# Reloads of keys and values issued by Pool instead of SyncE in a masked attention layer

## The chip, the cores and the metric

The kernel runs on one core of one Trainium2 chip. The metric is the device time of one execution in microseconds, the median of several runs. The profile is of one execution of the kernel before.

## The reference, cut to what matters

One layer of a graph network with 4096 nodes, 256 features and 8 heads of 32. The adjacency matrix, with ones added on the diagonal, masks the scores of every head.

```python
mask = adj.astype(float32) + eye(n)
q = (h @ Wq.T + bq).reshape(n, 8, 32)      # k and v in the same way
scores = einsum('nhd,mhd->hnm', q, k) / sqrt(32)
scores = where(mask[None] == 0, -1e9, scores)
ctx = einsum('hnm,mhd->nhd', softmax(scores), v).reshape(n, 256)
h1 = layer_norm(h + ctx @ Wo.T + bo)
return layer_norm(h1 + relu(h1 @ W1.T + b1) @ W2.T + b2)
```

## The kernel before, in words

Three stages follow one another. The first projects queries, keys and values. The second, by far the longest, is the attention. The third does the output projection, the two norms and the feed-forward part. The change lies in the second.

The 8 heads are worked on in two groups of four, since the keys and values of four heads fill the memory that they have (`k_stack[h]` and `v_sb`, one region per head h of the group). In each group the 4096 rows are taken in 32 tiles of 128 rows, and the tiles two by two, as a pair. A pair and a head make a unit: 4 units per pair, 64 per group, 128 in all. Tiles are numbered on through both groups, so tiles 32 to 63 and units 64 to 127 are the second group's. Tile 32 is row block 0 again.

In a unit TensorE scores the pair's queries against the head's keys (L551), VectorE adds the mask and finds the maxima (L691), ScalarE takes the exponentials (L663), TensorE turns them (L575), ScalarE and VectorE copy them out of the accumulators (L650, L716), and TensorE weighs the values with them (L595), whose result VectorE copies (L737). The units are interleaved by an order written out by hand: while unit v is turned and weighed, unit v+1 is scored. The first two scores of unit v+2 come just before the weighing of unit v. There are no barriers within the stage; every engine goes through its own list and waits on counting semaphores.

The mask of a tile is made by Pool in `convert_tile` (L113 to L139) from the integers of the adjacency matrix: the diagonal block first (L120, L123), then eight parts of 512 columns (L131), then the diagonal block is copied in (L137) and `mask_ready` counts up by one (L139). The parts come through two buffers, the diagonal block through one. VectorE waits for the masks of both tiles of a pair at the pair's first score (L688).

SP, the sync engine, brings the data. `load_tile` (L464) waits until the pair before last has been scored, issues four loads of queries (L110), waits until the tile before has been converted, issues the diagonal block (L471) and then eight parts (L474), each when a buffer is free. `store_pair` (L477) stores the rows of a pair that is done. All of SP's loads go through one DMA queue.

At the change of groups four heads of keys and values are replaced. `load_k(h)` (L451) waits for the last score of the first group's unit of head h, 60 + h, and issues four loads of 512 KB (32 partitions with a row of 16 KB each). `load_v(h)` (L459) waits until that unit has been weighed and issues one load of 512 KB. TensorE waits for `k_in[h]` before it scores unit 64 + h (L544), and for `v_in[h]` before it weighs it (L589). In the kernel before, SP issues these reloads between its tiles:

```python
load_tile(PAIRED * pair)          # pair == TURN: tile 32;  TURN + 1: tile 34
if pair == TURN: load_k(0)
if pair == TURN + 1: load_v(2); load_v(3)
load_tile(PAIRED * pair + 1)      # tile 33; tile 35
if pair == TURN: load_k(1)
store_pair(pair - 2)
if pair == TURN: load_v(0); load_k(2); load_v(1); load_k(3)
```

Pool's list in this stage is the conversion of tiles 2 to 63 and nothing else. In the first stage Pool converts tiles 0 and 1 and issues their loads itself (L205, L213), while SP issues the projections' loads and stores.

Of the kernel before, what the change touches and what calls it, by code (L numbers as in the profile page):

```python
# [5 lines left out]
def build_gnn_layer(nc, x, x_cols_dram, adj, Wq, bq, Wk, bk, Wv, bv, Wo, bo, W1, b1, W2, b2,  # L6
                    ln1_g, ln1_b, ln2_g, ln2_b, out):
    fp32, fp32r, bf16, i32 = (mybir.dt.float32, mybir.dt.float32r, mybir.dt.bfloat16, mybir.dt.int32)
    ALU, ACT, AX = mybir.AluOpType, mybir.ActivationFunctionType, mybir.AxisListType
    ds = bass.ds  # L10
# [5 lines left out]
    HEADS, DK = 8, 32  # L16
    GROUP = P // DK
    GROUPS = HEADS // GROUP
    STACK = 4
    K_HALF = (0, 1, 0, 1)  # L20
# [3 lines left out]
    TILES = N // P  # L24
    SUB = BANK // P
    BLOCKS = N // BANK
# [6 lines left out]
    PAIRED = 2  # L33
    EARLY = 2 * PAIRED
    WIDE = 2 * BANK
    PARTS = N // WIDE
    PASSES = PAIRED * PARTS
    UNITS = TILES * HEADS // PAIRED
    HALF_UNITS = UNITS // GROUPS
    EPS = 1e-5  # L40

    k_halves = nc.dram_tensor("k_halves", (2, D, N), fp32, kind="Internal").ap()
    q_halves = nc.dram_tensor("q_halves", (2, D, N), fp32, kind="Internal").ap()
    v_late = nc.dram_tensor("v_late", (GROUP, P, TILES, DK), fp32, kind="Internal").ap()
# [18 lines left out]
    with whole:  # L63
        sb, bank, sem = allocators(whole)
        ident = sb("ident", [P, P])
        v_sb = sb("v_sb", [P, GROUP, TILES, DK])
# [16 lines left out]
        k_stack = [sb(f"k_stack{h}", [P, N], fp32r) for h in range(GROUP)]  # L83
# [19 lines left out]
        halves_stored = [sem(f"halves_stored{i}") for i in range(2)]  # L103
        direct_stored = sem("direct_stored")
        v_stored = sem("v_stored")
# [7 lines left out]
        def convert_tile(pool, t, after_part=None):  # L113

            tg, buf, pair, side = t % TILES, t % EARLY, t // PAIRED, t % PAIRED
            diag, part, before = (early_diag_in, early_adj_in, 0) if after_part else (diag_in, adj_in, PAIRED)
            pool.wait_ge(diag, 16 * (t - before) + 16)
            if t > 0:
                pool.wait_ge(mask_ready, t)
            nc.gpsimd.tensor_scalar(mask_diag[:, :], adj_diag[:, :], 0.0, MASKED, ALU.is_equal,  # L120
                                    ALU.mult).then_inc(diag_step, 1)
            pool.wait_ge(diag_step, 3 * t + 1)
            nc.gpsimd.affine_select(out=mask_diag[:, :], in_=mask_diag[:, :], compare_op=ALU.not_equal,  # L123
                                    fill=0.0, base=0, pattern=[[-1, P]],
                                    channel_multiplier=1).then_inc(diag_step, 1)
            for c in range(CONVS):
                pool.wait_ge(part[c % 2], 16 * (CONVS // 2) * (t - before) + 16 * (c // 2) + 16)
                if t >= EARLY:

                    pool.wait_ge(masked, scores_of(GROUP * (pair - 2) + GROUP - 1, c // 2, side))  # L130
                nc.gpsimd.tensor_scalar(mask[buf][:, c * CONV:(c + 1) * CONV], adj_part[c % 2][:, :],  # L131
                                        0.0, MASKED, ALU.is_equal, ALU.mult).then_inc(adj_used, 1)
                if after_part:
                    after_part(c)
            pool.wait_ge(adj_used, CONVS * t + CONVS)
            pool.wait_ge(diag_step, 3 * t + 2)
            nc.gpsimd.tensor_copy(mask[buf][:, ds(tg * P, P)], mask_diag[:, :]).then_inc(diag_step, 1)  # L137
            pool.wait_ge(diag_step, 3 * t + 3)
            pool.sem_inc(mask_ready, 1)  # L139

        def scores_of(u, k, s):

            return PASSES * u + PAIRED * k + s + 1
# [234 lines left out]
        with ExitStack() as stage:  # L378
# [28 lines left out]
            k_in = [sem(f"k_in{h}") for h in range(GROUP)]  # L407
            v_in = [sem(f"v_in{h}") for h in range(GROUP)]
            scored = sem("scored")
# [5 lines left out]
            weighed = sem("weighed")  # L415
# [32 lines left out]

            @block.sync
            def _(sp):  # L450
                def load_k(h):  # L451

                    sp.wait_ge(scored, scores_of(HALF_UNITS - GROUP + h, PARTS - 1, PAIRED - 1))
                    rows = ds((GROUP + h) * DK, DK)
                    for r in range(STACK):
                        sp.dma_start(k_stack[h][r * DK:(r + 1) * DK, :].bitcast(fp32),
                                     k_halves[K_HALF[r], rows, :]).then_inc(k_in[h], 16)

                def load_v(h):  # L459

                    sp.wait_ge(weighed, HALF_UNITS - GROUP + h + 1)
                    sp.dma_start(v_sb[:, h, :, :], v_late[h]).then_inc(v_in[h], 16)

                def load_tile(t):  # L464
                    tg, pair = t % TILES, t // PAIRED
                    if t >= EARLY:

                        sp.wait_ge(scored, scores_of(GROUP * (pair - 2) + GROUP - 1, PARTS - 1, PAIRED - 1))
                        load_q(sp, t // TILES, tg, t % EARLY)
                    sp.wait_ge(mask_ready, t)  # L470
                    sp.dma_start(adj_diag[:, :], adj[ds(tg * P, P), ds(tg * P, P)]).then_inc(diag_in, 16)  # L471
                    for c in range(CONVS):
                        sp.wait_ge(adj_used, CONVS * t + c - 1)
                        sp.dma_start(adj_part[c % 2][:, :],  # L474
                                     adj[ds(tg * P, P), c * CONV:(c + 1) * CONV]).then_inc(adj_in[c % 2], 16)

                def store_pair(pair):  # L477
                    g, row = divmod(pair, TILES // PAIRED)
                    sp.wait_ge(normed, pair + 1)
                    for s in range(PAIRED):  # L480
                        sp.dma_start(ctx_dram[ds((PAIRED * row + s) * P, P), g * P:(g + 1) * P],
                                     ctx_rows[:, s, :, :].rearrange("p h d -> p (h d)")).then_inc(ctx_stored, 16)

                TURN = TILES // PAIRED
                PAIRS_IN_ALL = GROUPS * TURN
                for s in range(PAIRED):
                    load_tile(PAIRED + s)

                for par in range(2):
                    sp.wait_ge(halves_stored[par], 16 * 3 * BLOCKS // 2)  # L490
                sp.wait_ge(v_stored, 16 * BLOCKS)
                for pair in range(2, PAIRS_IN_ALL):

                    load_tile(PAIRED * pair)
                    if pair == TURN:
                        load_k(0)
                    if pair == TURN + 1:
                        load_v(2)
                        load_v(3)
                    load_tile(PAIRED * pair + 1)  # L500
                    if pair == TURN:
                        load_k(1)
                    store_pair(pair - 2)
                    if pair == TURN:
                        load_v(0)
                        load_k(2)
                        load_v(1)
                        load_k(3)

                store_pair(PAIRS_IN_ALL - 2)  # L510
                sp.wait_ge(scored, scores_of(UNITS - GROUP, PARTS - 1, PAIRED - 1))
                sp.dma_start(wo_cols[:, :, :], Wo.rearrange("(c p) n -> p c n", p=P)).then_inc(wts_in, 16)
                sp.dma_start(w1_cols[:, :, :], W1.rearrange("(c p) n -> p c n", p=P)).then_inc(wts_in, 16)
                sp.wait_ge(scored, scores_of(UNITS - GROUP + 1, PARTS - 1, PAIRED - 1))
                sp.dma_start(w2_cols[:, :, :], W2.rearrange("(m p) n -> p m n", p=P)).then_inc(wts_in, 16)

                sp.wait_ge(ctx_stored, 16 * ((GROUPS - 1) * TILES + 2 * SUB))
                for par in range(2):
                    sp.dma_start(ctx_in_sb[par][:, :, :], token_block(ctx_dram, par)).then_inc(ctx_in[par], 16)
                for k, a in row_names.items():  # L520
                    sp.dma_start(rows_of[k][:, :], a.partition_broadcast(P)).then_inc(rows_in, 16)
                sp.wait_ge(scored, scores_of(UNITS - GROUP + 2, PARTS - 1, PAIRED - 1))
                for par in range(2):
                    sp.dma_start(x_in_sb[par][:, :, :], token_block(x, par)).then_inc(xr_in[par], 16)
                with nc.allow_non_contiguous_dma(reason="eight columns of biases"):
                    sp.dma_start(b1_cols[:, :], b1.rearrange("(f p) -> p f", p=P)).then_inc(rows_in, 16)
                store_pair(PAIRS_IN_ALL - 1)
                sp.wait_ge(ctx_stored, 16 * TILES * GROUPS)

            @block.gpsimd  # L530
            def _(pool):
                for t in range(PAIRED, GROUPS * TILES):
                    convert_tile(pool, t)

            @block.tensor
# [542 lines left out]
```

## Time and profile before

| | |
|---|---|
| median of three runs (lowest, highest) | 2358.11 us (2355.88, 2359.44) |
| profiled execution | 2350.95 us, its span 2349.2 us |
| mean granted TensorE clock | 0.989 |
| TensorE busy | 2293.8 us (98%) |
| ScalarE busy | 1898.0 us (81%) |
| VectorE busy | 1815.7 us (77%) |
| Pool busy | 1069.9 us (46%) |
| SP's DMA queue | 161584 packets, 209.66 MB, 31.6% of 16 engines |
| Pool's DMA queue | 1344 packets, 4.33 MB, 0.6% |

Times in the rows are microseconds from the start of the span, and durations microseconds unless marked ns. PE is TensorE's matmul, DVE is VectorE, ACT is ScalarE, POOL is GpSimd; a q behind an engine's name is its sequencer, which issues DMAs and counts semaphores. A row of a timeline ends, in brackets, with the idle time of the engine before it and with what ended it. A DMA's time to landing runs from its issue to the semaphore that says it is there. The first stage ends at about 112 us, the attention at about 2060 us.

### The profile page before, as it was taken

What the parts mean: (1) busy time and instruction counts of PE and PEld (TensorE: products, weight loads), DVE (VectorE), ACT (ScalarE), POOL (GpSimd) and SP (SyncE); (2) the same over time, 40 slices, a digit from 0 to 9 for tenths busy, and PEclk for the clock granted to TensorE, in tenths of its full rate; (3) what the DMA queues carried; (4) which work ended last, traced back from release to release, by engine and by line L of the source; (5) the groups of instructions that cost most, each with busy time, mean ns of one, the idle gap of its engine ahead of it and who ended that gap; (6) DMA issues with size and microseconds to landing.
All of it is one profiled execution on the core that took longest, in us unless ns stands there. A gap on an engine that the chain in (4) does not pass through costs nothing. (4 is left out here: it accounts for less than half of the span.)

```text
span 2349.2 us, 50985 instructions
## 1 busy us (share of the span) xinstructions
PE 2293.8 (98%) x20224; PEld 1791.9 (76%) x20224; DVE 1815.7 (77%) x3636; ACT 1898.0 (81%) x2708; POOL 1069.9 (46%) x728
## 2 busy tenths in 40 slices
PE   8799999999999999999899999999999999989997
PEld 4478888888888888888788888888888888756665
DVE  3388888888888888888788888888888888645454
ACT  2189999999999999999899999999999999922221
POOL 5265555555555555543755555555555553000000
PEclk9889999999999999999999999999999999999999
DMA  9932332233333333347432232232322231301110
GB/s 262 317 89 83 87 85 80 81 85 86 86 87 86 87 87 86 87 112 186 119 90 84 81 87 85 84 87 77 87 85 86 77 88 48 93 21 54 54 36 18
DMA packets 163163, 217.24 MB, mean 92 GB/s; under 512 B 18512, under 2 KB 86864, under 8 KB 162416
## 3 DMA queue, kind: packets, MB, share of 16 engines
q1 hardware_dynamic: 161584, 209.66, 31.6%
q0 software_dynamic: 1344, 4.33, 0.6%
q8 instruction: 163, 2.67, 0.5%
q14 instruction: 72, 0.59, 0.1%
HBM read 182.46 MB, written 23.07 MB: 87 GB/s over the span
## 5 line engine op out<-in xcount | busy, mean ns | idle before, releaser
L691 DVE CUSTOM_DVE_ANT_0 exps<-score_ps,mask 128x1024 f32<-128x1024 f32 x1024 | 1227.7, 1218 | 55.4 <-PE score_ps L551 9.2
L131 POOL TENSOR_SCALAR mask<-adj_part 128x512 bf16<-128x512 int32 x512 | 980.1, 1923 | 273.0 <-DMA adj_part<-in_adj 259.6
L663 ACT ACTIVATE exps<-exps,neg_max 128x2048 f32<-128x2048 f32 x512 | 1021.7, 1998 | 21.3 <-DVE neg_max L702 21.3
L575 PE MATMUL turn_ps<-ident,exps 128*128 128x128 f32 x8192 | 1002.2, 275 | 3.8 <-ACT exps L663 2.3
L575 PEld LDWEIGHTS turn_ps<-ident,exps 128*128 128x128 f32 x8192 | 922.6, 142 | 81.3 <-ACT exps L663 4.1
L650 ACT ACTIVATE turned_sb<-turn_ps 128x512 f32<-128x512 f32 x1536 | 822.6, 598 | 122.3 <-PE turn_ps L575 122.3
L551 PE MATMUL score_ps<-k_stack,q_stack 128*128 128x512 f32 x2048 | 642.9, 426 | 14.6 <-DVE part_max L691 7.6
L595 PE MATMUL ctx_ps<-turned_sb,v_sb 128*32 128x256 f32 x8192 | 468.6, 381 | 0.0
L551 PEld LDWEIGHTS score_ps<-k_stack,q_stack 128*128 128x128 f32 x2048 | 339.4, 191 | 106.1 <-issue 58.8
L595 PEld LDWEIGHTS ctx_ps<-turned_sb,v_sb 128*32 128x32 f32 x8192 | 253.1, 110 | 200.4 <-issue 46.2
L716 DVE COPY turned_sb<-turn_ps 128x512 f32<-128x512 f32 x512 | 353.2, 690 | 40.6 <-PE turn_ps L575 12.0
L120 POOL TENSOR_SCALAR mask_diag<-adj_diag 128x128 bf16<-128x128 int32 x64 | 41.1, 643 | 607.6 <-DMA adj_diag<-in_adj 607.6
L737 DVE COPY ctx_cols<-ctx_ps 128x256 f32<-128x256 f32 x128 | 54.4, 425 | 214.0 <-PE ctx_ps L595 214.0
L903 PE MATMUL down_ps<-w_cols,hidden 128*128 128x256 f32 x512 | 112.0, 379 | 1.6 <-ACT hidden L964 1.6
L892 PE MATMUL up_ps<-h_t,w_cols 128*128 128x512 f32 x256 | 112.0, 595 | 1.5 <-ACT h_t L942 1.5
L903 PEld LDWEIGHTS down_ps<-w_cols,hidden 128*128 128x128 f32 x512 | 97.1, 190 | 16.3 <-ACT hidden L964 3.2
L663 ACT ACTIVATION_READ_ACCUMULATOR exps<-exps,neg_max 128x1 f32 x512 | 99.3, 194 | 0.0
L964 ACT ACTIVATE hidden<-up_ps,b_cols 128x512 f32<-128x512 f32 x64 | 44.0, 687 | 67.7 <-PE up_ps L892 67.7
L892 PEld LDWEIGHTS up_ps<-h_t,w_cols 128*128 128x128 f32 x256 | 48.0, 190 | 60.0 <-issue 57.4
L611 PEld LDWEIGHTS ctx_ps<-fold,ctx_cols 128*128 128x128 f32 x512 | 76.7, 190 | 12.0 <-DVE ctx_cols L737 1.0
L691 DVE DVE_READ_ACCUMULATOR2_ANT part_max<- 128x1 f32 x1024 | 84.8, 83 | 0.0
L287 PE MATMUL qk_ps<-x_cols,w_cols 128*128 128x512 f32 x128 | 63.0, 645 | 16.1 <-DVE direct L345 8.4
(56 smaller groups left out, 593.0 us busy)
## 6 DMA issues: line engine op xcount, KB each, us to landing
adj_part<-in_adj SPq DMA_DIRECT2D x496, 256.0 KB, 2.8
q_stack<-q_halves SPq DMA_DIRECT2D x256, 64.0 KB, 2.3
k_stack<-direct SPq DMA_DIRECT2D x64, 128.0 KB, 6.6
q_halves<-halves SPq DMA_DIRECT2D x16, 512.0 KB, 9.0
k_stack<-k_halves SPq DMA_DIRECT2D x16, 512.0 KB, 12.9
x_cols<-in_x_T SPq DMA_DIRECT2D x8, 512.0 KB, 8.8
adj_part<-in_adj POOLq DMA_DIRECT2D x16, 256.0 KB, 6.1
k_halves<-halves SPq DMA_DIRECT2D x8, 512.0 KB, 9.8
```

What stands on the lines that cost most here:

```text
L131: nc.gpsimd.tensor_scalar(mask[buf][:, c * CONV:(c + 1) * CONV], adj_part[c % 2][:, :], 0.0, MASKED, ALU.is_equal, ALU.mult).then_inc(adj_ ...
L287: last = nc.tensor.matmul(qk_ps[n % QK_BANKS][:, :], w_cols[w][:, c, f * P:(f + 1) * P], x_cols[:, c, b * BANK:(b + 1) * BANK], start=(c = ...
L551: last = nc.tensor.matmul(score_ps[s][:, c * BANK:(c + 1) * BANK], q_stack[pair_buf + s][:, h, :], k_stack[h][:, k * WIDE + c * BANK:k * W ...
L575: last = nc.tensor.transpose(turn_ps[n % TURN_BANKS][:, j * P:(j + 1) * P], part[:, kt * P:(kt + 1) * P], ident[:, :])
L595: last = nc.tensor.matmul(ctx_ps[j * DK:(j + 1) * DK, 0:PAIRED * P], v_sb[:, head, c * SUB + j, :], turned_sb[c][:, j, :, :].rearrange("p ...
L611: last = nc.tensor.matmul(ctx_ps[:, start:start + DK], ctx_cols[:, s * P:(s + 1) * P], fold[:, :], start=True, stop=True)
L650: nc.scalar.activation(turned_sb[c][:, :, s, :], turn_ps[fill_number(v, k, f) % TURN_BANKS][:, :].rearrange("p (j n) -> p j n", j=SUB), AC ...
L663: nc.scalar.activation(exps[s][:, cols], exps[s][:, cols], ACT.Exp, bias=neg_max[:, b, s:s + 1], scale=1.0, accum_out=half_sums[:, b, half ...
L691: nc.vector.tensor_tensor_reduce(out=exps[s][:, part_of(u, k)], in0=score_ps[s][:, :], in1=mask[u // GROUP % 2 * PAIRED + s][:, k * WIDE:( ...
L716: nc.vector.tensor_copy(turned_sb[c][:, :, s, :], turn_ps[fill_number(v, k, BY_DVE) % TURN_BANKS][:, :].rearrange("p (j n) -> p j n", j=SU ...
L892: last = nc.tensor.matmul(up_ps[m % 2][:, :], w1_cols[:, c, m * P:(m + 1) * P], h1_t[par][:, c, :], start=(c == 0), stop=(c == KB - 1))
L903: last = nc.tensor.matmul(down_ps[k][:, s * D:(s + 1) * D], hidden[:, m, (2 * k + s) * P:(2 * k + s + 1) * P], w2_cols[:, m, :], start=(m ...
```

## The change

The reloads leave SP's list and go into Pool's, with their waits. On Pool they stand between the conversions of tiles 32 and 35; SP keeps the tiles and the stores. Loads, sizes, destinations and semaphores are the same.

```diff
--- before.py
+++ after.py
@@ -448,19 +448,6 @@
 
             @block.sync
             def _(sp):
-                def load_k(h):
-
-                    sp.wait_ge(scored, scores_of(HALF_UNITS - GROUP + h, PARTS - 1, PAIRED - 1))
-                    rows = ds((GROUP + h) * DK, DK)
-                    for r in range(STACK):
-                        sp.dma_start(k_stack[h][r * DK:(r + 1) * DK, :].bitcast(fp32),
-                                     k_halves[K_HALF[r], rows, :]).then_inc(k_in[h], 16)
-
-                def load_v(h):
-
-                    sp.wait_ge(weighed, HALF_UNITS - GROUP + h + 1)
-                    sp.dma_start(v_sb[:, h, :, :], v_late[h]).then_inc(v_in[h], 16)
-
                 def load_tile(t):
                     tg, pair = t % TILES, t // PAIRED
                     if t >= EARLY:
@@ -481,8 +468,7 @@
                         sp.dma_start(ctx_dram[ds((PAIRED * row + s) * P, P), g * P:(g + 1) * P],
                                      ctx_rows[:, s, :, :].rearrange("p h d -> p (h d)")).then_inc(ctx_stored, 16)
 
-                TURN = TILES // PAIRED
-                PAIRS_IN_ALL = GROUPS * TURN
+                PAIRS_IN_ALL = GROUPS * TILES // PAIRED
                 for s in range(PAIRED):
                     load_tile(PAIRED + s)
 
@@ -490,22 +476,9 @@
                     sp.wait_ge(halves_stored[par], 16 * 3 * BLOCKS // 2)
                 sp.wait_ge(v_stored, 16 * BLOCKS)
                 for pair in range(2, PAIRS_IN_ALL):
-
                     load_tile(PAIRED * pair)
-                    if pair == TURN:
-                        load_k(0)
-                    if pair == TURN + 1:
-                        load_v(2)
-                        load_v(3)
                     load_tile(PAIRED * pair + 1)
-                    if pair == TURN:
-                        load_k(1)
                     store_pair(pair - 2)
-                    if pair == TURN:
-                        load_v(0)
-                        load_k(2)
-                        load_v(1)
-                        load_k(3)
 
                 store_pair(PAIRS_IN_ALL - 2)
                 sp.wait_ge(scored, scores_of(UNITS - GROUP, PARTS - 1, PAIRED - 1))
@@ -529,7 +502,36 @@
 
             @block.gpsimd
             def _(pool):
-                for t in range(PAIRED, GROUPS * TILES):
+                def load_k(h):
+
+                    pool.wait_ge(scored, scores_of(HALF_UNITS - GROUP + h, PARTS - 1, PAIRED - 1))
+                    rows = ds((GROUP + h) * DK, DK)
+                    for r in range(STACK):
+                        pool.dma_start(k_stack[h][r * DK:(r + 1) * DK, :].bitcast(fp32),
+                                     k_halves[K_HALF[r], rows, :]).then_inc(k_in[h], 16)
+
+                def load_v(h):
+
+                    pool.wait_ge(weighed, HALF_UNITS - GROUP + h + 1)
+                    pool.dma_start(v_sb[:, h, :, :], v_late[h]).then_inc(v_in[h], 16)
+
+                for t in range(PAIRED, TILES + 1):
+                    convert_tile(pool, t)
+                for par in range(2):
+                    pool.wait_ge(halves_stored[par], 16 * 3 * BLOCKS // 2)
+                pool.wait_ge(v_stored, 16 * BLOCKS)
+
+                load_k(0)
+                convert_tile(pool, TILES + 1)
+                load_k(1)
+                load_v(0)
+                load_k(2)
+                load_v(1)
+                load_k(3)
+                load_v(2)
+                convert_tile(pool, TILES + 2)
+                load_v(3)
+                for t in range(TILES + 3, GROUPS * TILES):
                     convert_tile(pool, t)
 
             @block.tensor
```

## Rows read from the trace of the kernel before

**Rows 1.** Busy tenths of TensorE in 40 equal slices of the span.

```profile
PE   8799999999999999999899999999999999989997
```

**Rows 2.** Waits: engine, line <- releaser: us in total, times, longest us.

```profile
DVE exps L691 <- POOLq L139: 9.2, 1, 9.2
```

**Rows 3.** Timeline of DVE, 1121 to 1160: start, us, engine, line, operation.

```profile
1121.05 0.42 DVE L737 COPY ctx_cols<-ctx_ps 128x256 f32<-128x256 f32 x1 [1.71 <-PE ctx_ps L595]
...
1141.06 1.22 DVE L691 CUSTOM_DVE_ANT_0 exps<-score_ps,mask 128x1024 f32<-128x1024 f32 x1 [9.20 <-POOLq L139]
1159.19 0.42 DVE L737 COPY ctx_cols<-ctx_ps 128x256 f32<-128x256 f32 x1 [1.71 <-PE ctx_ps L595]
```

**Rows 4.** Windows: length, busy of PE, PEld, DVE, ACT, POOL; clock, DMA share, GB/s.

```profile
1072.00:1096.00 24.00, 24.00 (x252) 18.77 (x251) 19.86 (x39) 22.77 (x33) 0.00 (x0) 1.00 1.02 213
...
1140.00:1142.00 2.00, 0.00 (x0) 0.00 (x0) 0.94 (x1) 0.00 (x0) 0.92 (x2) 0.50 0.07 17
```

**Rows 5.** Timeline of DVE (two rows) and of PE (two rows).

```profile
1072.00 1.23 DVE L691 CUSTOM_DVE_ANT_0 exps<-score_ps,mask 128x1024 f32<-128x1024 f32 x1 [0.24 <-PE score_ps L551]
...
1075.98 0.42 DVE L737 COPY ctx_cols<-ctx_ps 128x256 f32<-128x256 f32 x1 [1.60 <-PE ctx_ps L595]
...
1086.18 1.17 PE L551 MATMUL score_ps<-k_stack,q_stack 128*128 128x512 f32 x4
...
1116.22 1.17 PE L551 MATMUL score_ps<-k_stack,q_stack 128*128 128x512 f32 x4
```

**Rows 6.** Timeline of POOL around the change of groups.

```profile
1034.20 0.29 POOL L137 COPY mask<-mask_diag 128x128 bf16<-128x128 bf16 x1
...
1043.31 0.64 POOL L120 TENSOR_SCALAR mask_diag<-adj_diag 128x128 bf16<-128x128 int32 x1 [8.82 <-DMA adj_diag<-in_adj]
...
1062.71 0.29 POOL L137 COPY mask<-mask_diag 128x128 bf16<-128x128 bf16 x1
...
1097.39 0.64 POOL L120 TENSOR_SCALAR mask_diag<-adj_diag 128x128 bf16<-128x128 int32 x1 [34.39 <-DMA adj_diag<-in_adj]
...
1117.61 0.29 POOL L137 COPY mask<-mask_diag 128x128 bf16<-128x128 bf16 x1
...
1140.69 0.29 POOL L137 COPY mask<-mask_diag 128x128 bf16<-128x128 bf16 x1
```

**Rows 7.** Timeline of SP's issues around the change of groups.

```profile
1058.11 2.51 SPq L456 DMA_DIRECT2D k_stack<-k_halves  x4
...
1068.24 1.69 SPq L456 DMA_DIRECT2D k_stack<-k_halves  x4
...
1072.04 0.42 SPq L471 DMA_DIRECT2D adj_diag<-in_adj  x1
```

**Rows 8.** DMA issues of 1072.0 to 1072.4, then two of the whole span.

```profile
adj_diag<-in_adj SPq DMA_DIRECT2D x1, 64.0 KB, 25.3
...
adj_part<-in_adj SPq DMA_DIRECT2D x496, 256.0 KB, 2.8
...
adj_diag<-in_adj SPq DMA_DIRECT2D x62, 64.0 KB, 1.9
```

**Rows 9.** Line 205, Pool's DMA issues: ns min/median/max; their landing.

```profile
L205 POOL DMA_DIRECT2D adj_part<-in_adj x16: 553/592/742, 1.7 to 71.7; - x16
...
DMA to landing us min/median/max: 3.1/6.1/8.2
```

**Rows 10.** DMA queues from 53 to 56: packets, MB, share of 16 engines.

```profile
q1 hardware_dynamic: 145, 0.40, 66.3%
q0 software_dynamic: 75, 0.24, 37.4%
```

**Rows 11.** DMA queues of the whole span, Pool's.

```profile
q0 software_dynamic: 1344, 4.33, 0.6%
```

**Rows 12.** DMA from 1077 to 1080: all packets, and SP's queue.

```profile
DMA packets 61, 0.68 MB, mean 227 GB/s; under 512 B 19, under 2 KB 19, under 8 KB 19
...
q1 hardware_dynamic: 60, 0.67, 106.5%
```

## The prediction

> **What bounds the kernel now.** Read the page's 40 slices first: TensorE is busy in nine tenths of nearly every slice, except at the start, near the end, and at one place in the middle, the slice at about 1115 to 1175 us [rows 1]. That place is the change of groups, and it is what this change touches. Then the list of waits: of the 1024 masked scorings on VectorE one waited for Pool, 9.2 us [rows 2]. The timeline of VectorE puts it at 1141.06 us, in front of the first scoring of unit 68, which needs the masks of tiles 34 and 35 [rows 3]. TensorE follows the stall: at 1140 to 1142 it does nothing and its granted clock is 0.50, the lower of its two levels (1.2 GHz), so the first matmuls behind it are slow as well [rows 4]. What it costs in all: elsewhere a unit takes (1116.22 - 1086.18) / 2 = 15.02 us [rows 5]; from the copy of context columns at 1121.05 to the one two units later at 1159.19 are 38.14 us [rows 3]; 38.14 - 30.04 = **8.1 us** lost, clock included.
>
> Why the masks are late: follow Pool backwards [rows 6]. Tile 35 is ready at 1140.98, tile 34 at 1117.90, so tile 35 comes 23.1 us behind tile 34. Tile 34's diagonal block begins only at 1097.39, although tile 33 was done at 1063.00. SP had issued that block at 1072.04 [rows 7]; it took 25.3 us to land, where 1.9 us is usual [rows 8]. In front of it in SP's queue stood the reloads, three heads of keys issued from 1058.11 to 1069.9 and two of values, and the DMA engines were full (1.02) until 1096 [rows 4, 7]. So the bound is not SP's time nor Pool's, but the order within SP's DMA queue.
>
> **The change, part by part.**
>
> *SP loses 20 issues* (16 of keys, 4 of values; some 0.42 us each by the four at 1068.24 [rows 7]) and their waits. Tile 34's loads are then released by the last score of unit 63, at 1068.24, where the last keys stood first; they start 1.7 us sooner. That alone is worth little. What counts is that they no longer stand behind 7.3 MB in their own queue.
>
> *Pool gains 20 issues.* Its DMA issue took 0.59 us in the projection stage (0.55 to 0.74) [rows 9]: 11.8 us in all. Four come after tile 32, at 1034.5, and end at 1036.9. Tile 33's diagonal block then lands between 1036.5 (1.9 us after its issue) and 1043.3 (as before, when the same keys stood in front of it). A conversion took 1043.31 to 1063.00, 19.7 us, so tile 33 is ready between 1056.6 and 1063.0; I take 1060. Its masks are wanted at 1072.00 [rows 6, 5]; the cover is at least 9 us, and each us beyond it would be a us of stall. Ten issues follow (5.9 us, to 1066), then the wait for unit 63's last score (1068.2) with four issues (to 1070.6), then the wait for the weighing of unit 62, whose copy starts at 1075.98 [rows 5], and one issue, to 1076.6. Behind these waits stands tile 34's conversion. They cost nothing, because in the kernel before Pool stood idle from 1063.0 to 1097.4 [rows 6]; if tile 34's data came before 1076.6, it would wait for Pool until then, and from there to its limit (1108.8, below) are 32 us for a conversion that took 20.5 (1097.39 to 1117.90). The last issue comes while tile 35's diagonal block is on its way.
>
> *Keys and values must still be in time.* From 1060 the 7.3 MB of three heads of keys and three of values take 34.5 us at the 213 GB/s of those 24 us [rows 4], and some 5 us more beside SP's tiles: about 1100. Head 1 is wanted at 1086.2 and lands about 1071; head 3 is wanted at 1116.2 [rows 5] and lands about 1098. The last values start after tile 34 and are wanted a unit after 1132. There is 15 us of cover for each.
>
> *Tile 34 beside the reloads, the unknown term.* No row shows SP's loads beside reloads from Pool. The nearest rows are the other way round: in the projection stage Pool's 256 KB parts came beside SP's full queue. They landed in 3.1 to 8.2 us, median 6.1 [rows 9], where 2.8 is usual [rows 8]; in the 3 us from 53 on the Pool queue moved 0.24 MB and SP's 0.40, on engines that were full [rows 10]. So the two queues shared. I take 6.1, which is 3.3 us more for each 256 KB. Then the queries (256 KB from 1068.3) land at 1074.4, the diagonal block at about 1075, the first two parts at 1078.5 and 1081.8. A part's buffer is filled again 0.3 + 6.1 us after its conversion of 1.9 us, so the two buffers give two parts in 8.3 us, until the reloads end near 1100; after that two parts take the usual 4.7. The eight parts are through at about **1106.4**. The masks of unit 68 are wanted at 1131.86 (1141.06 less the wait of 9.20 [rows 3]), and tile 35 needs 23.1 us more, so the limit for tile 34 is 1108.8: no stall. With 3.1 us it is ready at 1098 (Pool free 1076.6, plus 20.5). With 8.2 us it is ready at about 1112, and 3.3 us of stall stay. Later is possible too (rivals).
>
> What moved there on both sides were short packets. Pool's queue carried 4.33 MB in 1344 packets, of which 18 x 16 are completions: 4.1 KB each [rows 11]. Whether a 16 KB row of keys stays whole there, no row shows.
>
> The Trainium skill, page "DMA: Bandwidth & Descriptors", section "Queues, rings and completion order", says that an engine takes turns between queues, a packet at a time. The two queues' shares agree with it [rows 10]; by it alone the size of Pool's packets decides between the forecast and the first rival.
>
> *Sum.* The stall of 8.1 us goes, nothing is added to the path: the profiled execution of 2350.95 us (span 2349.2) becomes 2342.9. The median of the runs shown, 2358.11, lies 7.2 above that execution; by it the forecast is **2350.0 us**. What is late next is nothing near: tile 35 is ready at 1129.5, 2.4 us ahead of its use, and the units go on at 15.02.
>
> **The rivals.**
>
> *A part of the stall stays.* A row of keys is 16 KB and holds an engine for 1.25 us (in 3 us 16 engines served some 41 such rows at a share of 1.065 [rows 12]), four times as long as the 4 KB packets from which I took 6.1. If each turn costs a tile's load so much, it lands in 8.2 us or more, tile 34 is ready at 1112 to 1115, and 3 to 6 us of stall stay: 2353 to 2356. For it speaks that SP's queue holds rows of 16 KB; against it that Pool's packets so far were 4.1 KB.
>
> *No gain.* The same 16 engines carry the same bytes, and they are full until 1096 whoever issues. If tile 34 gets its data only when the reloads are through, it starts near 1097 as before, and the time is 2356 to 2360. Against it stand Pool's landings beside a full queue [rows 9]. The Trainium skill, same page, section "Issuing engines are not separate DMA queues", argues for it: issuing from several engines saves only the issuing time. No run here has tested that for the order of arrival.
>
> *Slower.* Pool's rows of keys not only share but come first: SP's queries and diagonal block are 40 rows for each engine, with 5 completions, and if one of those waits for one 16 KB row each time, 45 turns outlast the reloads. Tile 33's block too waits 8 such turns, so the later reloads start near 1064.5 and end near 1102. Tile 34 then starts at 1102.6, is ready at 1124.0, tile 35 at 1147.1: 15.2 us of stall where 9.2 were, 2364. It decides from the point where tile 34's diagonal block lands after 1097.4. Against it stand again Pool's landings and the two queues' shares [rows 9, 10]; for it only the sizes.
>
> **How the numbers follow.** Forecast 0.48 (2348 to 2352.5 with the runs' own spread), part of the stall 0.22, no gain 0.15, slower 0.13, anything else 0.02. The range 2347.5 to 2360 leaves out slower and the unnamed rest. Within 0.2% (4.7 us) is what a measurement of this kernel cannot tell from no change. Faster by more: the forecast and a third of the partial case, 0.56. Same: the rest of that, no gain, and a mild form of the third, 0.32. Slower: 0.12.
>
> **What would show it.** In the changed kernel's trace: tile 34's diagonal block landing well under 10 us after its issue; its conversion starting near 1077 and ready before 1108.8; no wait of VectorE for Pool at unit 68, and a granted clock of 1.00 through 1120 to 1160; Pool's 20 issues near 0.6 us each; keys ahead of their units. The forecast is wrong if that block lands later than 1090, if a conversion's parts come more than 5 us apart, if VectorE waits for Pool at unit 64 (tile 33 late), or if TensorE waits for keys.

## The result: slower by 0.2%, a longer wait at unit 68

| | before | changed |
|---|---|---|
| median of 20 runs (lowest, highest) | 2357.45 us (2351.01, 2359.44) | 2361.41 us (2356.19, 2366.92) |
| profiled execution | 2350.95 us | 2359.72 us |
| VectorE's wait for Pool at unit 68, same execution | 9.2 us | 17.2 us |

The ratio of the changed kernel to the one before is 1.0019, with a 95% interval of 1.0012 to 1.0026. The forecast was 2350.0 us, with a range of 2347.5 to 2360. The change made the kernel slower by 4 us, not faster by 8. The prediction held 0.2% to be too little for a measurement of this kernel to tell; with 20 runs of each the interval leaves out 1.

The waits of the changed kernel (engine, line, releaser: us in total, times, longest) show the same single wait as [rows 2], longer. Its line numbers are higher by two.

```profile
DVE exps L693 <- POOLq L139: 17.2, 1, 17.2
```

VectorE's timeline of the changed kernel, beside [rows 3]:

```profile
1122.27 0.43 DVE L739 COPY ctx_cols<-ctx_ps 128x256 f32<-128x256 f32 x1 [1.71 <-PE ctx_ps L597]
...
1150.28 1.22 DVE L693 CUSTOM_DVE_ANT_0 exps<-score_ps,mask 128x1024 f32<-128x1024 f32 x1 [17.21 <-POOLq L139]
...
1168.10 0.42 DVE L739 COPY ctx_cols<-ctx_ps 128x256 f32<-128x256 f32 x1 [1.71 <-PE ctx_ps L597]
```

From copy to copy are 45.83 us; less two units of 15.02 that is 15.8 us lost, 7.7 more than the 8.1 of before. The two profiles differ by 8.8; the other 1.1 us were there before the change of groups (tile 32's queries were issued 1.2 us later).

Pool's timeline of the changed kernel, beside [rows 6], shows where the masks lost their time:

```profile
1034.96 2.05 POOL L510 DMA_DIRECT2D k_stack<-k_halves  x4 [0.75 <-PE score_ps L553]
...
1051.20 3.81 POOL L131 TENSOR_SCALAR mask<-adj_part 128x512 bf16<-128x512 int32 x2 [6.19 <-DMA adj_part<-in_adj]
...
1065.44 0.29 POOL L137 COPY mask<-mask_diag 128x128 bf16<-128x128 bf16 x1
1066.30 2.03 POOL L510 DMA_DIRECT2D k_stack<-k_halves  x4 [0.57 <-POOL mask L137]
...
1077.45 0.54 POOL L516 DMA_DIRECT2D v_sb<-v_late  x1 [4.14 <-PE ctx_ps L597]
1107.39 0.65 POOL L120 TENSOR_SCALAR mask_diag<-adj_diag 128x128 bf16<-128x128 int32 x1 [29.40 <-DMA adj_diag<-in_adj]
...
1127.40 0.29 POOL L137 COPY mask<-mask_diag 128x128 bf16<-128x128 bf16 x1
...
1149.91 0.29 POOL L137 COPY mask<-mask_diag 128x128 bf16<-128x128 bf16 x1
```

Pool had issued 19 of its 20 loads by 1078 and then stood 29.4 us for tile 34's diagonal block, although that block was no longer behind the reloads in its queue. The changed kernel's DMA issues (count, KB, median us to landing) answer to [rows 8], first those from 1071.2 to 1071.3:

```profile
adj_diag<-in_adj SPq DMA_DIRECT2D x1, 64.0 KB, 36.1
```

Then those from 1072 to 1080:

```profile
adj_part<-in_adj SPq DMA_DIRECT2D x2, 256.0 KB, 37.3
```

The queues of the changed kernel say why, first from 1080 to 1088 (packets, MB, share of 16 engines):

```profile
q0 software_dynamic: 153, 1.62, 97.3%
q1 hardware_dynamic: 152, 0.07, 5.7%
```

Then from 1075 to 1103:

```profile
q0 software_dynamic: 737, 5.69, 92.8%
q1 hardware_dynamic: 733, 0.37, 7.5%
```

And Pool's queue over the whole span:

```profile
q0 software_dynamic: 2688, 14.81, 2.6%
```

Pool's queue (q0) and SP's (q1) moved the same number of packets, one for one, but from 1080 to 1088 these were 1.62 MB against 0.07. Over the span Pool's queue has 1344 packets more than in [rows 11], of which 20 x 16 are completions. So 1024 packets carry the reloads' 10.48 MB. The values' 2.1 MB in rows of 4 KB are 512 of them; the keys' 8.39 MB are the other 512, **16 KB each**: a row of keys stays one packet. The Trainium skill, page "DMA: Bandwidth & Descriptors", section "Queues, rings and completion order", has the engines take turns by packets; this window agrees. Its section "SWDGE vs HWDGE vs iDMA" prefers packets of at most 4096 B on Pool's path; for these rows the measurement shows four times that, and it decides.

### The profile page after: what moved, and what is told of

It is laid out like the page before. It is cut to its first block and busy times, and to the rows that moved or that the text cites. A ratio compares the mean times of both kernels' runs of the same rounds, so it can differ in the third digit from the quotient of the medians.

```text
span 2358.0 us, 50987 instructions
## 1 busy us (share of the span) xinstructions
PE 2294.3 (97%) x20224; PEld 1792.1 (76%) x20224; DVE 1816.3 (77%) x3636; ACT 1897.8 (80%) x2708; POOL 1080.6 (46%) x748
## 5 line engine op out<-in xcount | busy, mean ns | idle before, releaser
L693 DVE CUSTOM_DVE_ANT_0 exps<-score_ps,mask 128x1024 f32<-128x1024 f32 x1024 | 1228.0, 1218 | 63.1 <-POOLq L139 17.2
## 6 DMA issues: line engine op xcount, KB each, us to landing
k_stack<-k_halves POOLq DMA_DIRECT2D x16, 512.0 KB, 15.2
```

The costliest lines, as they stand in the source:

```text
L693: nc.vector.tensor_tensor_reduce(out=exps[s][:, part_of(u, k)], in0=score_ps[s][:, :], in1=mask[u // GROUP % 2 * PAIRED + s][:, k * WIDE:( ...
```

## The experiments

Two theories. **Turns**: the engines take one packet of each queue in turn, so a load of SP waits its own number of packets per engine times the length of Pool's packet. **Full engines** (the rival "no gain"): the same bytes pass the same engines, and the tile's data land when the reloads are through, whatever the order. The edits are shown abridged.

**Pool's keys in rows of 4 KB.** Same bytes, four packets for one (TensorE waits for twice as many loads accordingly):

```diff
-   pool.dma_start(k_stack[h][rows r], k_halves[K_HALF[r], rows, :])
+   for e in range(2):      # every other run of 1024 columns
+       pool.dma_start(k_stack[h][rows r] as "p (c e n)" [:, :, e, :], k_halves[...] the same)
```

> The changed kernel, with each row of keys loaded by Pool as four runs of 4 KB instead of one of 16 KB (two loads of two runs each, so 32 issues instead of 16 and the same bytes). Theory of turns: the engines take one packet of SP's queue and one of Pool's in turn, so what SP's loads of tile 34 wait for is their own packets (45 per engine up to the diagonal block) times the length of Pool's packet. With packets of 0.31 us in place of 1.25 the diagonal block lands 15 to 18 us after its issue at about 1071 (36 us in the changed kernel), tile 34 is ready near 1114 instead of 1127.7, VectorE waits for Pool 2 to 6 us instead of 17.2, and the time is 9 to 14 us below the changed kernel's profile. Theory of full engines: the bytes and the engines are the same, the diagonal block still lands when the reloads are through, about 1103 to 1107, and the wait stays at 15 to 18 us.

Pool's timeline in this kernel:

```profile
1086.51 0.64 POOL L120 TENSOR_SCALAR mask_diag<-adj_diag 128x128 bf16<-128x128 int32 x1 [6.20 <-DMA adj_diag<-in_adj]
...
1118.90 0.29 POOL L137 COPY mask<-mask_diag 128x128 bf16<-128x128 bf16 x1
```

Its wait at unit 68 (us in total, times, longest):

```profile
DVE exps L697 <- POOLq L139: 9.6, 1, 9.6
```

And Pool's queue over its span:

```profile
q0 software_dynamic: 4480, 14.81, 2.6%
```

The bytes are those of the changed kernel, the packets more, and the diagonal block begins 20.9 us sooner. That is as turns have it, and full engines cannot. The ratio to the kernel before is 1.0002 (0.9993 to 1.0011): the change's loss is gone. The parts behind the block came more slowly than expected: tile 34 was ready at 1119.2 and not 1114, the wait was 9.6 us and not 2 to 6, and the execution (2353.94 us) lay 5.8 us below the changed kernel's and not 9 to 14. The experiment with both edits shows why.

**The parts before the queries.** Packets of Pool as in the changed kernel, fewer of SP's in front:

```diff
-   load_q(...)                       # tile 34: first
    diagonal block, eight parts
+   if t == TILES + 2: load_q(...)    # tile 34: last
```

> The changed kernel, with the four loads of queries of tile 34 issued after its diagonal block and its eight parts instead of before them. Nothing else moves; Pool's packets stay at 16 KB. Theory of turns: 9 packets per engine stand before the diagonal block is there instead of 45, so it lands about 9 x 1.27 = 11.4 us after its issue, near 1081; the first two parts need 9 turns each and land near 1092 and 1104, the reloads end at 1105, tile 34 is ready near 1121 and the wait at unit 68 falls from 17.2 to about 10.5 us. Theory of full engines: the diagonal block lands with the end of the reloads as before, near 1105, and the wait stays at 15 to 18 us.

Pool's timeline in this kernel:

```profile
1081.50 0.64 POOL L120 TENSOR_SCALAR mask_diag<-adj_diag 128x128 bf16<-128x128 int32 x1 [3.77 <-DMA adj_diag<-in_adj]
...
1122.75 0.29 POOL L137 COPY mask<-mask_diag 128x128 bf16<-128x128 bf16 x1
```

Its wait at unit 68:

```profile
DVE exps L696 <- POOLq L139: 13.4, 1, 13.4
```

And the landing of the diagonal block, from its DMA issues of 1069 to 1072:

```profile
adj_diag<-in_adj SPq DMA_DIRECT2D x1, 64.0 KB, 12.2
```

9 packets per engine up to the block instead of 45, and it landed 12.2 us after its issue instead of 36.1, with the same reloads beside it. That 11.4 were expected is in part luck: SP's first packet moved only at 1075.5, 6.3 us after the issue at 1069.18, and the 9 turns then took 5.9 us, 0.65 us each and not 1.27. The wait fell by 3.8 us where 6.7 were expected: the third part came late (converted from 1106.90), as in the next experiment. Ratio to the kernel before 1.0008 (1.0000 to 1.0017).

**Both edits.**

> Both edits at once: Pool's keys in runs of 4 KB, and tile 34's queries behind its parts. Theory of turns: the diagonal block lands about 9 x 0.35 = 3 us after the 2 us that it always takes, so tile 34 is held by Pool's own issues (to about 1081) and its parts come every 4 us; it is ready near 1107, no wait at unit 68 or one below 2 us, and a time 6 to 9 us below the kernel before. Theory of full engines: as the changed kernel, a wait of 15 to 18 us and a time above the kernel before.

Pool's timeline in this kernel:

```profile
1080.99 0.64 POOL L120 TENSOR_SCALAR mask_diag<-adj_diag 128x128 bf16<-128x128 int32 x1 [1.82 <-DMA adj_diag<-in_adj]
...
1116.81 0.29 POOL L137 COPY mask<-mask_diag 128x128 bf16<-128x128 bf16 x1
```

Its wait at unit 68:

```profile
DVE exps L700 <- POOLq L139: 6.2, 1, 6.2
```

SP's timeline from 1080 to 1088 has one issue, tile 34's third part:

```profile
1085.77 0.33 SPq L462 DMA_DIRECT2D adj_part<-in_adj  x1
```

The two queues from 1086 to 1090:

```profile
q0 software_dynamic: 265, 0.87, 104.1%
q1 hardware_dynamic: 1, 0.00, 0.0%
```

And from 1091.5 to 1094:

```profile
q0 software_dynamic: 104, 0.34, 61.0%
q1 hardware_dynamic: 105, 0.22, 42.5%
```

Better than the kernel before (0.9987, 0.9978 to 0.9996), but a wait of 6.2 us stays where 2 were the limit expected. The median, 2351.71 us, is 4.5 below the kernel before in the same series, where 6 to 9 were expected. The turns cost what I had counted: from 1091.5 to 1094 the queues moved one packet for one. What neither theory had is the time before them. The third part was issued at 1085.77, and SP's first packet of it moved at 1091.3, 5.5 us later (the queues read in steps of 0.1 us); meanwhile Pool's queue had the engines almost to itself. With Pool's keys in 4 KB rows alone the third part, issued at 1091.40, moved its first packet at 1097.2. In the kernel before, with nothing from Pool beside it, a part issued at 1124.40 moved its first packet at 1125.3. What holds SP's first packet back no run shows.

**The kernel before, with the keys spread between the parts, all on SP.**

```diff
-   load_tile(33); load_k(1); store_pair(14); load_v(0); load_k(2); load_v(1); load_k(3)
-   load_tile(34); load_v(2); load_v(3); load_tile(35)
+   load_tile(33, one load of head 1 after each two parts); store_pair(14); load_v(0); load_k(2); load_v(1)
+   load_tile(34, one load of head 3 after each two parts); load_v(2); load_tile(35); load_v(3)
```

> The kernel before, all loads on SP, with the four loads of head 1 between the parts of tile 33 and the four of head 3 between the parts of tile 34, instead of in one piece behind tile 33; the values of head 2 stand before tile 35, those of head 3 behind it. Theory of turns and order (what is in front of a tile's loads in a queue sets when they land): at unit 63's end only the keys of head 2 and two heads of values are in front of tile 34, 3.1 MB or 15 us from about 1063 to 1066, so its diagonal block lands near 1080, tile 34 is ready near 1105 and tile 35 near 1130: a wait at unit 68 of 0 to 3 us instead of 9.2, tile 33 ready by 1070 (wanted at 1072), and a time 5 to 8 us below the kernel before. Theory of full engines: the same bytes pass in the same time, so tile 34 still starts near 1095 and the time stays within 2 us of the kernel before.

Pool's timeline in this kernel:

```profile
1083.88 0.64 POOL L120 TENSOR_SCALAR mask_diag<-adj_diag 128x128 bf16<-128x128 int32 x1 [15.69 <-DMA adj_diag<-in_adj]
...
1106.37 0.29 POOL L137 COPY mask<-mask_diag 128x128 bf16<-128x128 bf16 x1
...
1130.14 0.29 POOL L137 COPY mask<-mask_diag 128x128 bf16<-128x128 bf16 x1
```

VectorE's timeline at the first score of unit 68:

```profile
1134.16 1.22 DVE L691 CUSTOM_DVE_ANT_0 exps<-score_ps,mask 128x1024 f32<-128x1024 f32 x1 [0.24 <-PE score_ps L551]
```

Tile 35 is ready 3.7 us ahead of its use, VectorE waits for the score alone, and the median of 5 runs is **2345.53 us**: ratio 0.9961 (0.9948 to 0.9973). That is 10.7 us below the median before in the same series (2356.18), more than the 5 to 8 expected. This version beats both kernels. Full engines, which expected the time within 2 us of before, falls here.

**The same spread, issued by Pool.** The order is that of the spread on SP up to the last values; the 16 KB rows are in Pool's queue.

```diff
-   convert_tile(33); load_k(1)  ...  load_k(3); load_v(2); convert_tile(34); load_v(3)
+   convert_tile(33, one load of head 1 after each two parts); load_v(0); load_k(2); load_v(1)
+   convert_tile(34, one load of head 3 after each two parts); load_v(2); load_v(3)
```

> The changed kernel with the spread that did away with the wait when SP issued: Pool issues the four loads of head 1 between the parts of tile 33 and the four of head 3 between the parts of tile 34, in 16 KB rows. Same spread, other issuer. Theory of order alone (only how much is in front at unit 63's end counts): as with SP, no wait at unit 68 or one below 2 us, and a time 8 to 12 us below the kernel before. Theory of turns (Pool's 16 KB rows alternate with SP's packets, 2 KB and 512 B): at tile 34's 45 packets the queue of Pool still holds head 2 and two heads of values, some 30 turns, so the diagonal block lands with their end near 1087 and not near 1080; beside head 3 each further row costs 1.25 us; tile 34 is ready at 1113 to 1117, VectorE waits 4 to 8 us, and the time is 3 to 7 us above that of the spread on SP. Tile 33 may come near its limit of 1072 to 1073; each us beyond it is a wait at unit 64.

Pool's timeline in this kernel:

```profile
1088.18 0.64 POOL L120 TENSOR_SCALAR mask_diag<-adj_diag 128x128 bf16<-128x128 int32 x1 [16.30 <-DMA adj_diag<-in_adj]
```

Its wait at unit 68:

```profile
DVE exps L693 <- POOLq L141: 6.5, 1, 6.5
```

The block starts at 1088.18 (1087 expected by turns), the wait is 6.5 us, the median 2351.57, 6 us above the spread on SP; ratio to before 0.9981 (0.9970 to 0.9992). So the order alone doesn't do it; the issuer matters. Whether by the turns is not shown here, for the issuer also changes the time of issue. The keys of head 2 in SP's timeline of the spread on SP:

```profile
1064.62 1.87 SPq L456 DMA_DIRECT2D k_stack<-k_halves  x4
```

And in Pool's timeline here:

```profile
1069.39 1.96 POOL L512 DMA_DIRECT2D k_stack<-k_halves  x4
```

SP ran ahead of Pool's conversion of tile 33; Pool comes to these loads only behind it, 4.8 us later. That alone could make the 4.3 us by which the block starts later (1083.88 with SP).

**Keys of three heads left out**, one execution (TensorE's waits for these keys are left out too):

```diff
-   for r in range(STACK):
+   for r in range(STACK if h == 0 else 0):
```

> The changed kernel with the reload of the keys of heads 1 to 3 left out, so that the second group's scores of these heads use the first group's keys; everything else stays, the values are loaded by Pool. Both theories of contention: tile 34's loads find only three heads of values (1.6 MB, 4 KB rows) beside them, the diagonal block lands within 6 us, no wait at unit 68, and the span is 13 to 15 us below the changed kernel's 2358.0, near the 2344.1 of the spread on SP. If a wait of more than 3 us stays, something other than the keys' transfer (Pool's waits, the values) makes the masks late.

Pool's timeline in this kernel:

```profile
1079.35 0.67 POOL L120 TENSOR_SCALAR mask_diag<-adj_diag 128x128 bf16<-128x128 int32 x1
...
1098.67 0.29 POOL L137 COPY mask<-mask_diag 128x128 bf16<-128x128 bf16 x1
```

The landing of its diagonal block, from its DMA issues of 1072.4 to 1072.6:

```profile
adj_diag<-in_adj SPq DMA_DIRECT2D x1, 64.0 KB, 3.5
```

And Pool's queue over its span:

```profile
q0 software_dynamic: 2112, 8.52, 1.2%
```

No wait at unit 68, span 2343.6 us, the block there after 3.5 us. Pool's new waits and the values' loads are still there, so neither is the cause: the keys' loads are. Their issues on Pool are gone too, but with twice as many of them (rows of 4 KB, above) the block came sooner, not later; that leaves the transfer. Both theories expected this run alike. It also shows the size of a packet directly: 12 loads of keys fewer are 576 packets fewer, 192 of them completions, so 384 packets carried the 6.29 MB, 16 KB each.

**Both kernels again**, one execution each, nothing edited.

> The kernel before, unchanged, for a second profile: its first profile (2350.95 us, a wait of 9.2 us at unit 68) lies 6 us below the median of its runs, while the changed kernel's profile (2359.72 us, 17.2 us) lies 2 us below its own. If the wait at unit 68 varies from run to run, this profile shows another wait, 10 to 16 us, and a span longer by about as much. If the wait is 9 to 10 us again while the span is longer, the difference lies in another stage.

> The changed kernel, unchanged, for a second profile. Theory of turns: the diagonal block of tile 34 lands again with the end of the reloads, 33 to 38 us after its issue, and the wait is 16 to 20 us. If the wait varies freely, from 9 to 20 us, one profile of each kernel says little about the change.

The wait at unit 68 in this run of the kernel before:

```profile
DVE exps L691 <- POOLq L139: 12.7, 1, 12.7
```

VectorE's copies before and behind it, beside [rows 3]:

```profile
1125.04 0.42 DVE L737 COPY ctx_cols<-ctx_ps 128x256 f32<-128x256 f32 x1 [1.71 <-PE ctx_ps L595]
...
1166.53 0.42 DVE L737 COPY ctx_cols<-ctx_ps 128x256 f32<-128x256 f32 x1 [1.71 <-PE ctx_ps L595]
```

And the wait in this run of the changed kernel:

```profile
DVE exps L693 <- POOLq L139: 17.6, 1, 17.6
```

The wait of the kernel before varies (9.2 and 12.7 us, executions of 2350.95 and 2358.46); the changed kernel's two agree (17.2 and 17.6, 2359.72 and 2364.06). The first profile of before was one of its best. Of the 7.5 us between its two executions only 3.4 lie at the wait (41.49 us from copy to copy where 38.14 were); 4.0 lie before the change of groups, so the time did not grow "by about as much" as the wait. The second pair differs by 4.9 us of wait and 5.6 us of time, near the 4.0 us between the medians. Why the wait of before varies is open.

## Why the prediction was wrong, by its own steps

- **What bounds the kernel: right.** Its price was too low: the profile's 8.1 us came from a short wait. The second profile of before lost 11.5 us in the same place (41.49 - 30.04), and by the medians the spread on SP gains 10.7 us.
- **"Tile 34 beside the reloads, the unknown term": wrong, and this step failed.** It took 6.1 us for the landing of a part, with 8.2 as the upper end; the diagonal block took 36.1 and the first parts 37.3. The 6.1 came from [rows 9] and [rows 10], where both queues held packets of at most 4.1 KB. I wrote that no row shows whether a 16 KB row stays whole, and still took the value of short packets as if the bytes were shared. Packets are, not bytes: 152 against 153. Nor did [rows 10] agree with turns, as I wrote: it has 75 packets against 145. SP's 45 packets per engine up to the block, of at most 512 B, cost 45 turns. First, SP's first packet moved only at 1075.5, 6.0 us after the queries were issued; the 45 turns then took 31.8 us, until the block landed at 1107.3. That is 0.7 us each and not a key row's 1.25, since the 4 KB rows of the values and the completions in Pool's queue took turns too (5.69 MB in 737 packets, 7.7 KB on the mean).
- **Tile 33: later than its range.** Expected at 1056.6 to 1063.0, it was ready at 1065.7. Its diagonal block came at once, but Pool stood 6.19 us for a part beside head 0. The stall that this could have cost at 1072 did not come, but the later reloads started at 1066.3 and not 1060, where SP had issued head 1 at 1058.11 [rows 7]. The turns account for the gain that didn't come. That the kernel became slower, with the block 10.0 us later than before, fits this start 8.2 us later (1.2 us of each were there ahead of the change of groups); it is argued from the two timelines, and no run tried it alone.
- **Pool's issues: right.** 20 issues of 0.49 to 0.59 us, and its waits were hidden: it stood 29.4 us for data afterwards.
- **Keys in time: right in the sign, tight in size.** TensorE did not wait for them; head 3's last load landed at about 1107 where 1098 was expected, 10 us ahead of its use. The start was 6.3 us later, and the sum had the bytes too low: three heads of keys and three of values are 7.9 MB, 36.9 us at that rate, while 7.3 MB are three and two.
- **The rival "slower" was what happened**, at a chance of 0.13: it gave 1102.6, 1124.0 and 1147.1 for tile 34's start, its end and tile 35's, and 15.2 us of wait. Measured were 1107.4, 1127.7, 1150.2 and 17.2. Its 2364 is 2.6 above the median. Its count of packets, 45 turns, was the better working of the unknown term than the row that I took as nearest. That its times came so close is in part luck: the turns took 0.7 us and not 1.25, the first of them came late, and by its own start of 1102.6 and a conversion of 20.5 us tile 34 is ready at 1123.1, not 1124.0. The landings and shares that I set against it came from packets a quarter as long.

## What to carry to other kernels

A load that is moved to another engine's queue no longer stands behind the transfers there, but it then takes turns with them, packet for packet: count its packets per engine, multiply by the mean length of the other queue's packets, and add the time until its first packet moves (4 to 6 us here beside a full queue, 0.9 without) before calling it freed. Short rows lose such turns against long ones (0.07 MB against 1.62 in the same 8 us). Where two streams compete, look at when each is issued, too: spreading the long one between the short loads gave more from SP's list (0.9961) than from Pool's (0.9981), which came to the loads 4.8 us later, and both ran faster than Pool's whole heads (1.0019).

## What the runs showed of the hardware that I had not expected

A row of 16 KB on Pool's queue is one packet, while Pool's shorter rows had come in packets of 4.1 KB each. Beside packets of 4 KB SP's queue also got one packet for one, 0.22 MB in rows of 2 KB against 0.34 MB. But a load of SP issued beside Pool's full queue moved its first packet only 4.1 to 6.3 us after its issue (6.0 in the changed kernel, 1069.45 to 1075.5; 4.1 with the keys in 4 KB rows, 1069.09 to 1073.2), where 0.9 us passed in the kernel before.
